# Reordering work around the normalised rows: first rows of the second feed-forward made inside the attention, weights, couplings and statistics at other steps, other filling products

### Which function is being tuned?

```
x = x + 0.5 * ffn(layernorm(x))
x = x + attention(layernorm(x))      # 16 heads of 16, a local window of 128 and global random features (24)
x = x + 0.5 * ffn(layernorm(x))      # the same weights

def ffn(x):                          # NUM_CYCLES = 3, BASE_COUPLING = 0.1
    gf = global_net(x.mean(axis=1))  # 256 -> 128 -> 64 -> 1, gelu, sigmoid
    out = x
    for _ in range(3):
        tf = coupling_net(out)       # 256 -> 256 -> 128 -> 64 -> 1, gelu, sigmoid
        coupling = 0.1 + adaptive_range * (0.7 * gf + 0.3 * tf - 0.5) * 2
        out = out + coupling * twist(out)   # [o_r,o_i,p_r,p_i] -> [p_r,-p_i,-o_r,o_i]
    return out
```

### What does the change do?

Of the second feed-forward, the moments and standard deviations of the first 16 blocks, the negated weights and the normalised rows of tiles 0 and 1 are made at the end of the attention; the arrays that hold them are allocated around both. In the first feed-forward the three conversions of the projection weights go from step 18 (ScalarE) and 19 (VectorE) to steps 5 to 8, the couplings of tiles 4 to 7 and the last aggregation of statistics go behind the last rotation, and in both feed-forwards `shift` and `finish` of tiles 0 to 3 are cut into two halves at two steps. In the second, the couplings of tiles 4 to 7 go to the step of their last coupling. The numbers and places of filling products on TensorE (their results are not read) change.

```diff
+        def starting_arrays(scope):
+            return dict(w1_neg=sb("ffn2_w1_neg", [P, D1], F32, scope),
+                        y_next=..., moments=..., std=..., rstd=...)
-        def ffn(name, first, last, stage=None):
+        def ffn(name, first, last, stage=None, start=None):
+            WEIGHT_STEPS = (5, 6, 7)
+            finished_at = {}
+            for t in range(TILES_B if first else TILES):
+                n = order.index((t, CYCLES - 1)) + 4
+                for k, blocks in enumerate([range(0, 2), range(2, BLK_T)] if t < TILES_B else [range(BLK_T)]):
+                    finished_at.setdefault(n + k, []).append((t, blocks))
+            couplings_at = {order.index((t, 1)) + 3: [t] for t in range(TILES_B)}
+            if first:
+                couplings_at[JOBS - 2] = [4, 5]
+            else:
+                couplings_at.update({order.index((t, 2)) + 3: [t] for t in range(TILES_B, TILES)})
+                STARTED = 2 if start else 0
...
# TensorE
                         def turn_normed(tile):
-                            pe.wait_ge(xn_ready, tile + 1)
+                            if tile >= STARTED:
+                                pe.wait_ge(xn_ready, tile + 1 - STARTED)
...
-                        else:
-                            fill(4)
                         turn_normed(0)
-                        pe.wait_ge(w_ready, 1)
+                        if not start:
+                            pe.wait_ge(w_ready, 1)
...
                             if first and n == JOBS + 2:
+                                fill(2, ps1[:, 1, :])
                                 stage["first_keys"](pe)
                             if 3 <= n < JOBS + 3:
                                 gate_product(n - 3)
                             if first and n == JOBS + 1:
+                                fill(3, ps1[:, 1, :])
                                 stage["first_turn"](pe)
...
-                            if first and n == 20:
+                            if first and n == 24:
                                 stage["feature_bias_product"](pe)
# ScalarE
+                            if first and n in WEIGHT_STEPS:
+                                stage["weights_high"](act, WEIGHT_STEPS.index(n))
                             if first and n == 18:
-                                stage["weights_high"](act)
-                            if n >= 4 and order[n - 4][1] == CYCLES - 1 and not (first and order[n - 4][0] >= TILES_B):
-                                shift(order[n - 4][0])
+                                stage["features_high"](act)
+                            for tile, blocks in finished_at.get(n, []):
+                                shift(tile, blocks)
# VectorE
-                            statistics_of(*parts[0])
-                            negate_weights()
-                            deviations(0)
-                            for tile in range(TILES_B):
+                            for tile in range(STARTED, TILES_B):
                                 normalise(tile)
...
-                            if 3 <= n < JOBS + 3 and order[n - 3][1] == 1:
-                                first_couplings(n - 3)
-                            if 3 <= n < JOBS + 3 and order[n - 3][1] == 2 and not (first and order[n - 3][0] >= TILES - 2):
+                            for tile in couplings_at.get(n, []):
+                                if first and tile == TILES_B:
+                                    dve.wait_ge(final_done, 2 * BLK_T * TILES_B)
+                                    stage["aggregate"](dve, TILES_B - 1)
+                                    stage["features_low"](dve)
+                                first_couplings(order.index((tile, 1)))
+                            if first and n == JOBS:
+                                stage["reciprocals"](dve, 0)
+                                stage["normalise"](dve, 0)
+                                stage["feature_bias"](dve)
+                                stage["normalise"](dve, 1)
+                            if first and n == JOBS + 1:
+                                stage["x_lows"](dve, 0)
+                                for tile in range(TILES_B, TILES - 2):
+                                    last_coupling(order.index((tile, CYCLES - 1)))
+                            if 3 <= n < JOBS + 3 and order[n - 3][1] == 2 and not (first and order[n - 3][0] >= TILES_B):
                                 last_coupling(n - 3)
...
-                            if first and n == 19:
-                                stage["weights_low"](dve)
-                            if first and n == 21:
-                                stage["feature_bias"](dve)
-                            if first and n == JOBS + 1:
-                                stage["reciprocals"](dve, 0)
-                                stage["normalise"](dve, 0)
-                                stage["normalise"](dve, 1)
-                            if n >= 4 and order[n - 4][1] == CYCLES - 1 and not (first and order[n - 4][0] >= TILES_B):
-                                finish(order[n - 4][0])
-                                if first:
-                                    dve.wait_ge(final_done, 2 * BLK_T * (order[n - 4][0] + 1))
-                                    stage["aggregate"](dve, order[n - 4][0])
+                            if first and n - 1 in WEIGHT_STEPS:
+                                stage["weights_low"](dve, WEIGHT_STEPS.index(n - 1))
+                            for tile, blocks in finished_at.get(n, []):
+                                finish(tile, blocks)
+                                if first and blocks[-1] == BLK_T - 1 and tile < TILES_B - 1:
+                                    dve.wait_ge(final_done, 2 * BLK_T * (tile + 1))
+                                    stage["aggregate"](dve, tile)
...
# late_finish, inside the projections
                                 if tile < TILES - 2:
+                                    first_couplings(order.index((tile + 2, 1)))
                                     last_coupling(order.index((tile + 2, CYCLES - 1)))
# weights_high / weights_low: one of (w_q, w_k, w_v) per call; the feature weights' parts split off
-                    def weights_high(act):
+                    def weights_high(act, i):
+                    def features_high(act):
+                    def weights_low(dve, i):
+                    def features_low(dve):
...
# attention: TensorE
+                                    if s == 1:
+                                        fill(3, ps_local[:, :])
...
-                                fill(8, pairs[MAX_PAIR][:, 0, :])
+                                fill(5, pairs[MAX_PAIR][:, 0, :])
# attention: ScalarE, after the last block's sums
+                                act.wait_ge(next_counted, 1)
+                                nc.scalar.activation(start["std"][:, 0:BLK_B], start["moments"][:, 0:BLK_B, 1], ACT.Sqrt,
+                                                     bias=eps_col[:, 0:1]).then_inc(next_std, 1)
                                 context_turned(LAST, TURN_PAIR)
# attention: VectorE
+                                def next_moments():
+                                    dve.wait_ge(rows_counted, BLK_B)
+                                    for blk in range(BLK_B):
+                                        a = nc.vector.bn_aggr(start["moments"][:, blk, :], stats[:, blk, :])
+                                    a.then_inc(next_counted, 1)
+                                    nc.vector.tensor_scalar(start["w1_neg"][:, :], w1[:, 1, :], -1.0, None, ALU.mult)
+                                def next_rows():
+                                    dve.wait_ge(next_std, 1)
+                                    nc.vector.reciprocal(start["rstd"][:, 0:BLK_B], start["std"][:, 0:BLK_B]).then_inc(next_rstd, 1)
+                                    dve.wait_ge(next_rstd, 1)
+                                    for tile in range(2):
+                                        rows = start["y_next"][:, 2 + tile, :, :].rearrange("p m (i c) -> p (m i) c", c=DM)
+                                        for i in range(BLK_T):
+                                            blk = tile * BLK_T + i
+                                            nc.vector.tensor_scalar(rows[:, i, :], x_tok[:, blk, :], start["moments"][:, blk, 0:1],
+                                                                    start["rstd"][:, blk:blk + 1], ALU.subtract, ALU.mult)
...
+                                    if s == LAST:
+                                        next_moments()
                                 normalise(LAST, SUM_PAIR)
+                                next_rows()
                                 add_output(LAST, TURN_PAIR)
...
-                attention_blocks(scope)
+                start = starting_arrays(scope)
+                attention_blocks(scope, start)
+                ffn("ffn2", False, True, start=start)
```

(56 more changed lines are left out.)

5 lines of the change are left out of this document (2 added, 3 removed).

### What did one profiled run look like?

The page is one execution under the profiler, slowest core; times in us unless marked ns, Lnnn a source line. Parts: engine busy times, 40 slices in busy tenths (PEclk is TensorE's granted clock), DMA queues, the critical chain, the costliest instruction groups (busy, mean ns, idle before and its releaser), DMA issues. The chain is left out here.

```text
span 1121.4 us, 41901 instructions
## 1 busy us (share of the span) xinstructions
PE 1028.7 (92%) x18125; PEld 681.2 (61%) x18125; DVE 740.4 (66%) x1705; ACT 665.5 (59%) x1321; POOL 177.9 (16%) x212
## 2 busy tenths in 40 slices
PE   5999978999889999999999999999999998999983
PEld 3454444444457777777777677777777775454441
DVE  6286896997457566666756575666667554186696
ACT  3786876765454545545464545455454634686886
POOL 2400000333331121212112211212121110000000
PEclk9999988999989999999999999999999999999987
DMA  6000000545621111112111111111121100000112
GB/s 233 1 1 1 1 1 1 183 176 211 217 54 33 42 37 34 45 27 51 28 42 37 45 33 42 36 33 46 27 51 27 27 4 1 0 1 1 37 39 76
DMA packets 86630, 55.62 MB, mean 50 GB/s; under 512 B 54320, under 2 KB 78896, under 8 KB 85296
## 3 DMA queue, kind: packets, MB, share of 16 engines
q1 hardware_dynamic: 85920, 52.68, 15.5%
q10 hardware_dynamic: 528, 0.26, 0.1%
HBM read 27.50 MB, written 25.17 MB: 47 GB/s over the span
## 5 line engine op out<-in xcount | busy, mean ns | idle before, releaser
L2037 DVE TENSOR_TENSOR feats<-pair,gmask 128x1024 f32<-128x1024 f32 x120 | 147.0, 1225 | 130.4 <-PE pair L1681 130.4
L1920 ACT ACTIVATE probs<-pair 128x1024 f32<-128x1024 f32 x120 | 121.6, 1013 | 133.9 <-PE pair L1762 133.9
L2017 DVE TENSOR_REDUCE neg_max<-pair 128x4 bf16<-128x640 f32 (+1 forms) x128 | 103.6, 810 | 45.9 <-PE pair L1633 36.0
L365 PE MATMUL ffn_ps<-ffn_act,packed 128*128 128x512 f32 x192 | 100.9, 650 | 0.0
L1509 POOL TENSOR_TENSOR qf_low<-qf,qf_high 128x512 f16<-128x512 f32 x32 | 37.3, 1166 | 367.4 <-ACT qf_high L1905 367.4
L327 PE MATMUL ffn_ps<-xn_ch,packed 128*128 128x512 f32 x192 | 92.4, 604 | 0.0
L1681 PE MATMUL pair<-qf_high,kf_high 32*128 32x128 f16 x992 | 90.1, 215 | 2.2 <-DVE v_ext L1988 0.9
L1681 PE MATMUL pair<-qf_low,kf_high 32*128 32x128 f16 x992 | 89.7, 214 | 0.0
L1681 PE MATMUL pair<-qf_high,kf_low 32*128 32x128 f16 x992 | 89.7, 214 | 0.0
L1708 PE MATMUL ps_local<-probs,v_ext 128*32 128x128 f32 x1984 | 68.7, 279 | 9.7 <-ACT probs L1920 7.9
L1708 PE MATMUL ps_global<-feats,v_ext 128*32 128x128 f32 x1984 | 73.8, 277 | 0.3
(11 more groups left out here) (262 smaller groups left out, 2480.6 us busy)
## 6 DMA issues: line engine op xcount, KB each, us to landing
log_blk<-log_k SPq DMA_DIRECT2D x31, 256.0 KB, 3.1
x_tok<-L_attn_x_dram SPq DMA_DIRECT2D x8, 512.0 KB, 8.3
k_strips<-qk_split SPq DMA_DIRECT2D x32, 128.0 KB, 2.3
q_strips_high<-qk_split SPq DMA_DIRECT2D x32, 128.0 KB, 2.3
q_strips_low<-qk_split SPq DMA_DIRECT2D x32, 128.0 KB, 2.3
log_k<-ffn_yz SPq DMA_DIRECT2D x4, 1024.0 KB, 4.2
log_k<-ffn_y_next SPq DMA_DIRECT2D x4, 1024.0 KB, 4.2
k_mix<-k_strips SPq DMA_DIRECT2D x32, 128.0 KB, 2.6
```

The source lines that it names most:

```text
L365: nc.tensor.matmul(ps2[:, :], w2[:, k, :], act1[:, k, :], start=(k == 0), stop=(k == MCH - 1)).then_inc(l2_done, 1)
L1920: nc.scalar.activation(probs[:, g, :, :, :].rearrange("p h s q -> p (h s q)"), src.rearrange("p h s q -> p (h s q)"), ACT.Exp)\
L2017: nc.vector.tensor_reduce(neg_max[:, ROWS * rows:ROWS * (rows + 1), GS * half:GS * (half + 1)], pairs[Q_PAIR[g]][:, :, :].rearrange("p b ( ...
L2037: m = nc.vector.tensor_tensor(feats[:, g, :, :, :].rearrange("p h s q -> p h (s q)"), src.rearrange("p h s q -> p h (s q)"), flat(gmask[:, ...
```

### How fast was the old version?

| what | value |
|---|---|
| time, median of 3 runs | 1125.48 us (1124.81 to 1130.87) |
| the profiled execution's own time | 1123.53 us |
| its span in the trace | 1121.4 us |
| mean granted TensorE clock | 0.971 of full speed |
| TensorE busy | 1028.7 us (92%) |
| VectorE busy | 740.4 us (66%) |
| ScalarE busy | 665.5 us (59%) |
| GpSimd busy | 177.9 us (16%) |

### What happened to the run time?

The kernel now needs 1.1% less time.

The changed kernel takes 1112.17 us (median of 16 runs, 1107.83 to 1118.71) against 1124.30 us of the kernel before (16 runs, 1119.86 to 1131.22): a ratio of 0.9894, with a 95% interval of 0.9874 to 0.9914, so about 12 us less. The profiled execution has a span of 1108.6 us, 12.8 us less than the one before.

A forecast was written before the change was run, and what follows sets the result against it. VectorE was taken as the limit around the first feed-forward's last jobs, busy 14.46 of 15 us. Terms 7 + 2.5 + 3 = 12.5 us off 1125.5 gave 1113 us, range 1104 to 1121 us.

The forecast's parts named there:

- the 7 us forecast up to the attention: First feed-forward's last jobs to the projections: about 10 us won, about 3 us back in busy stretches, net 7 us.
- The first projections about 10 us earlier, 3 us of it come back: First feed-forward's last jobs: work leaves VectorE's full stretch; two couplings and the earlier weights return about 3 us elsewhere.
- Halves of the ScalarE shift: First feed-forward's last jobs: halving ScalarE's 3.18 us shift, behind which, with three conversions, TensorE idled 4.38 us; no separate size.
- 2.5 us at the second feed-forward's start: Rows of tiles 0 and 1 ready beforehand; 2 to 3 us of added VectorE work mostly fits a wait; 2.5 us gained.
- 3 us in the second feed-forward's last jobs, less its tail: Halved shift (TensorE gap 2.08 us) and later couplings give 3 us there, less a tail doing the couplings after all.
- The way to the other side: Weights in first steps and missing fillings stall VectorE, drop TensorE's clock: 15 us lost, 10 won, 1130 us; slower had 0.05.

### Why was the prediction right?

The forecast was 1113 us, 12.5 us less; measured are 1112.17 us, 12.1 us less than the kernel before. The main cause is VectorE's relief in the first feed-forward's last jobs. There every rotation was followed by small work on the same engine: from one rotation's last addition to the next it took 4.43 us before and takes 3.20 us now. With only the couplings of tiles 4 to 7 put back the last rotation came 3.7 us later, with only the weight conversions put back 4.9 us later (2.8 with the bias product of TensorE left at its late step), against the 6.5 us by which the kernel before is late. These parts do not add up to the whole, and the statistics of tile 3, which went behind the last rotation too, were not put back alone: how the 6.5 us divide stays open. The filling products ahead of the first keys add 2.2 us (by the kernel without them); 6.6 us at the first projection's conversion of turned rows and these make 8.8 of the 9.0 us measured at the second tile. Second comes the second feed-forward's start: with its first rows made there again, the way from the attention's last context conversion to the first gelu of the third layer took 2.9 us more.

The total is closer than its terms. In the traces, the 7 us forecast up to the attention are 5.7, the 2.5 at the second feed-forward's start 3.5, and the 3 less a tail in its jobs 2.2; that the misses cancel is luck.

**"The first projections about 10 us earlier, 3 us of it come back": right in kind, both sizes too large.** It is 6.6 us at the first conversion and 9.0 at the second; by the last tile a net 1.4 have come back (3.0 by the fifth tile, of which 1.6 were won again, with the granted clock at 0.83 and then 1.00 where it had been 0.94 in both stretches). The 10 us were read from VectorE's idle time behind the full stretch, which went from 9.75 to 3.0 us. But the first conversion also waits for the square root and the turn: from the last rotation's addition to it 9.05 us pass now and 9.17 passed before. That 1.9 us of the gain are given back at the attention's start (mean granted clock from 300 to 340 us 0.87 before, 0.83 after) was not in the sum; one profile of each cannot say whether this belongs to the change.

**"Halves of the ScalarE shift" as a part of that gain: wrong in the first feed-forward.** The prediction counted on the gap of 4.38 us that TensorE had behind the shift and three weight conversions of ScalarE, and on the halved clock after it. The gap was real, but VectorE was the one that everybody waited for. With shift and finish in one piece the first conversion came 0.8 us earlier, not later, although TensorE had a gap of 2.8 us there, and the granted clock was 0.66 from 150 to 160 us with and without the halves. The step that failed is taking a gap of TensorE, with a halved clock behind it, for a price in an interval in which the trace shows VectorE without a gap. The shift and the conversions were not put back together, so what the full 4.38 us cost is not shown.

**"2.5 us at the second feed-forward's start": under-sized.** The traces before and after differ by 3.5 us there, and the undoing of the rows alone showed 2.9. The 2.67 us of rows put ahead of the last output addition delayed it by 0.65 us only: it starts 3.21 us after the last sum of the context (931.64 - 928.43) instead of 2.56 (938.18 - 935.62), since VectorE had waited 2.14 us for TensorE there. The turn then follows the start of the last statistics after 0.75 us.

**"3 us in the second feed-forward's last jobs, less its tail": right in size.** 3.3 us were gained and 1.2 given back in the tail. There both parts are needed: with shift and finish in one piece 3.9 us were lost, with the couplings between the rotations 3.4 us; each alone takes the whole gain away. Without the halves VectorE's rotations waited 9.8 us for gates that stand behind the shift on ScalarE, and the granted clock was 0.83 instead of 1.00 from 1050 to 1080 us; the two were not separated.

**The way to the other side** (the weight conversions stalling the first steps, missing fillings dropping the clock): the conversions did cost 0.5 us in jobs 4 to 7. By job 8 this was gone again; TensorE is busy 39.5 of the 40 us from 100 to 140. The clock did not fall where fillings were taken away: it was 1.00 from 921 to 944 us.

How far single timings go: the ratios of the kernels with one part undone to the kernel before lie between 0.9876 and 0.9931 with intervals of 0.005 to 0.011 in width, and all of them overlap that of the change, 0.9874 to 0.9914. What separates the parts is the position of the same instruction in the traces, which agrees to 0.03 us where code and granted clock agree. Where the clock differs, the same code drifts: the kernel with the rows of the second feed-forward put back is off by 0.1 to 1.0 us up to the attention's first context and by 4.1 us more by its last block but one, all before its code differs. The shares stated here are of one profile each.

A wait placed in TensorE's queue costs whatever stands behind it: with the weight conversions and the bias product moved back TensorE stood 2.59 us in front of the bias product, and the gate product behind it, whose input was ready at 157.28 us, started at 162.82, behind the bias product. The Trainium skill states the order behind this under "PSUM — Partial Sum Buffer", section "Engine vs sequencer instructions": matmuls start and complete in program order. The trace agrees, with these 2.59 us.

### What carries over to other kernels?

Where a loop goes round through one engine, count what that engine does between two links of the loop: small instructions there cost nearly their full length here (1.23 us of a coupling's 1.45), and behind the last link more of them stand now without a cost that shows (9.05 us from the last rotation to the first conversion, 9.17 before). A gap on another engine in the same interval, even with a fall of its clock, was no gain to be had here while the first engine had no gap of its own; where it had one, as in the second feed-forward, both had to go together. Split a change of a per cent by the positions of one instruction in two traces, and not by the total times, and see first how far two traces of the same code drift apart.

### What did the runs show of the hardware?

The cost of a short wait can double through the clock: 2.8 us of delay at the last rotation, with the weights put back and the bias product left late, became 6.4 us at the first projection; a gap of 3.2 us on TensorE was followed by 10 us at a mean granted clock of 0.51, with TensorE busy 9.3 of them. Five filling products (2.7 us of TensorE's time, 1.56 and 1.13 by their lines in the timeline) kept the clock at 1.00 where it was 0.66 without them. And the attention's start, with programs that differ there by three filling products at most, took 66.4 to 69.6 us in eight profiles, with the clock at half for shorter or longer.
